# Pair products in 64-column tiles, and value projections, taps and silu inside their own group's softmax and weight phase

## The chip, the cores and the metric

The kernel runs on 8 cores of one Trainium2 chip, each core with its own half of one of four sequences. The metric is device time in microseconds of the slowest core. Before the change the median of 3 runs is 301.71 us (300.83 to 301.79).

## The reference

One decoder layer on x of shape 4 x 256 x 256 (batch, tokens T, width 256). Only its first part, the attention, is touched:

```python
q = silu_conv(h @ Wq, cq); k = silu_conv(h @ Wk, ck)       # 16 heads of 128, causal conv of 4 taps, then silu
v = silu_conv(h @ Wv, cv); w = l2norm(silu_conv(h @ Ww, cv))
g = log_sigmoid(h @ Wf1 @ Wf2); beta = sigmoid(h @ Wb)
for t in range(T):                                          # per head
    Sk = Sk * exp(g_t) + outer(k_t, beta_t * w_t)
    a  = softmax(scale * (q_t @ Sk))
    Sv = Sv * exp(g_t)[:, None] + outer(beta_t * w_t, v_t)
    o_t = a @ Sv
o = rmsnorm(o) * norm_w * sigmoid(h @ Wg1 @ Wg2 + bg2)
x1 = layernorm(x + o @ Wo)
```

Behind it stand an expert layer chosen by token number, a mixture of 2 of 6 experts, and two more layer norms. They are not changed.

## The kernel before

Everything is float32. The 16 heads are worked in G = 4 groups (h = 0 to 3) of NS = 4 heads, so that a tile has 128 partitions and N = 4 x 256 = 1024 columns. The recurrence over t is not run step by step: it is cut into LEVELS = 8 levels. At level l the tokens are blocks of 2u with u = 2^(l-1), and each block's left half acts on its right half through decays that are products along the block.

Each engine has its own program, written out by hand in order, and engines meet only at semaphores that count. `body(h, ...)` of each engine is one group. One group has four stretches:

- **Levels.** For l = 1 to 8 TensorE runs `a_level(l+1)` (the pair products of left keys and right queries, four matmuls of 128 x 128 with 128 columns, one for each head), `t_level(l+1)` (four transposes of the decayed suffixes), `s_level(l)` (four matmuls that make the logits of the level) and `piece(ORDER[l])`, half a kind of the next group's projections. VectorE runs `mask(l+1)`, which multiplies the pair products by a block mask while it takes them out of PSUM, `scale(l)`, and `dve_taps` of the next group's piece l-1 (six operations: three taps for each of two heads). ScalarE keeps and gathers the parts of the decays, copies the transposes (`copy_rt`) and makes the first tap of a piece (`act_tap`). GpSimd multiplies the decays of the levels (`update`) and adds scaled logits (`add`).
- **Softmax.** The logits are transposed (line 758), VectorE takes row maxima, ScalarE the exponentials, and the probabilities are transposed back (line 767). Between these stand `piece(2 * T_V)` and four `pe_value_step`, the two halves of the next group's value projection.
- **Weights.** `near_tiles` (line 781) and the two matmuls behind it (lines 808 and 812) make weights for k = 0 to 8. Near ones have a stationary of 64 columns and write partitions 0 to 63 and 64 to 127 in turn. VectorE picks them with `copy_predicated` (line 1329) one behind the other; TensorE waits for these where it reuses a bank: k = 4 to 7 for the pick k-4 (counted from the diagonal), k = 8 for the fifth pick. Behind k = 5 `values` transposes the values (line 635). On VectorE the taps of the first half of the next group's values stand behind the third pick, those of the second half between `qk_product` and `qk1_product` behind the last pick. ScalarE takes `act_silu` of W, the values, K and Q, then copies values (`act_values`, line 982), near weights (line 1124), level seven (line 1127) and the cross weights (line 1130), loads its exp table (line 1131) and makes the norm of the next w (`act_logs`, `act_exps`).
- **Outputs.** Outputs (lines 827 and 830), the product with Wo of the group before (line 661), `diagonal(h+1)`, `bw_product(h+1)` (line 1220), which the next group's GpSimd chain begins with, and the norm.

The first group's projections stand ahead of all this in the order of `FIRST`, values last; the fourth group projects nothing. The projection pieces share two banks, J[0] and J[1]. SyncE issues the loads in order: weights of a kind for group h + 2 when group h + 1 has used them, and the mixture's weights (2259 KB, over the attention's weights) when the last projection is done and the third group's outputs are made.

Of the kernel before, what the change touches and what calls it, by code (L numbers as in the profile page):

```python
# [31 lines left out]
P = 128  # L32
# [55 lines left out]
CONV_PIECES = 8  # L88
PIECES = 12
ORDER = (0, 1, 2, 3, 4, 5, 8, 9, 10, 11, 6, 7)  # L90
# [8 lines left out]


# [39 lines left out]
def build(nc, a):  # L140
# [140 lines left out]

    def compact(t, l):
        return t.rearrange("p (n h) -> p n h", h=1 << (l - 1))
# [22 lines left out]
    proj = sem("projected")  # L306
    y0 = sem("first_tap")
# [149 lines left out]
    FIRST_DONE = [max(FIRST.index(2 * k), FIRST.index(2 * k + 1)) + 1 for k in range(6)]  # L457
# [3 lines left out]
    def _(sp):  # L461
# [34 lines left out]
        for which in sorted(range(6), key=lambda k: FIRST_DONE[k]):  # L496
            sp.wait_ge(proj, FIRST_DONE[which])
            load_kind(1, which)
# [4 lines left out]
        def body(h, par, n, last, ahead):  # L503
# [3 lines left out]
            if ahead:  # L507
                for which in sorted(range(6), key=kind_done):
# [16 lines left out]
        sp.dma_start(ctx_sb, a["w_ctx"]).then_inc(d_tail[1], 16)  # L525
        sp.wait_ge(ln_x, LN_BLOCKS)
# [4 lines left out]
    def pe_piece(pe, h, i, bank=None):  # L531
# [4 lines left out]
        elif i < 2:  # L536
            if h > 0:
                pe.wait_ge(cvt, 3 * HP * (CONV_PIECES * h - 1 + i))
            if i == 1 and h > 2:
                pe.wait_ge(wo_a, h - 2)  # L540
        elif i < 6 or h == 0:
            pe.wait_ge(cvt, 3 * HP * (CONV_PIECES * h + i - 1))
        elif i < CONV_PIECES:
            pe.wait_ge(sgd, 4 * h + i - 3)
        elif i < CONV_PIECES + 2:
            pe.wait_ge(cvt, 3 * HP * (CONV_PIECES * h + i - 3))
        else:
            pe.wait_ge(sgd, 4 * h + i - CONV_PIECES - 1)
# [14 lines left out]
    def pe_value_step(pe, h, n):  # L563
        i, which = 2 * T_V + 1, T_V
        if n == 0:
            pe.wait_ge(d_w[which], 16 * (h + 1))
            pe.wait_ge(sgd, 4 * h + i - 3)
        j, c = n // DC, n % DC
        o = which * KIND_COLS + (c * NS + HP + j) * P
        mm = nc.tensor.matmul(J[1][:, j * T:(j + 1) * T], wts[:, o:o + P], x_t[:, c * T:(c + 1) * T],  # L570
                              start=(c == 0), stop=(c == DC - 1))
        if n == HP * DC - 1:
            mm.then_inc(proj, 1)
# [3 lines left out]
    def _(pe):  # L577
# [67 lines left out]
        pe.wait_ge(d_cst, 32)  # L645
        keep_warm(7)
# [28 lines left out]
        def body(h, par, n, last, ahead):  # L675
# [7 lines left out]
            def wo_pieces():  # L683
                if not last:
                    pe.wait_ge(cvt, 3 * HP * CONV_PIECES * (h + 2))
# [3 lines left out]
            def a_level(l):  # L689
# [5 lines left out]
                for b in range(NS):  # L695
                    mm = nc.tensor.matmul(out[:, b * P:(b + 1) * P], left_stationary(keys, kl_t, b, l),  # L696
                                          right_of_batch(queries, b, l), start=True, stop=True)
# [63 lines left out]
            piece(2 * T_V)  # L761
# [3 lines left out]
            for i in range(NBLK):  # L765
# [24 lines left out]
            for k, l in enumerate(W_ORDER, 1):  # L790
# [24 lines left out]
                if k == 5:  # L815
# [127 lines left out]

    def act_silu(act, h, par, which):
        act.wait_ge(cvt, 3 * HP * (CONV_PIECES * h + 2 * (which + 1)))
# [39 lines left out]
    def _(act):  # L985
# [32 lines left out]
        for i in range(CONV_PIECES, PIECES):  # L1018
            first_sigmoid(i)
        first_tap(6)  # L1020
# [6 lines left out]
        first_tap(7)  # L1027

        def body(h, par, n, last, ahead):
# [67 lines left out]
            if not last:  # L1097
                nc.scalar.preload_act_table_set("sigmoid_and_others")
                for i in range(CONV_PIECES, PIECES):
# [556 lines left out]
```

## Time and profile before

| what | value |
|---|---|
| median of 3 runs | 301.71 us |
| profiled execution, its time | 301.62 us |
| span of its slowest core (core 0) | 299.8 us |
| spans of the other cores | 295.6 to 298.1 us |
| TensorE busy | 276.5 us, 92% |
| VectorE busy | 214.6 us, 72% |
| ScalarE busy | 198.5 us, 66% |
| GpSimd busy | 148.8 us, 50% |

The engines are named PE (matmul), PEld (weight load of TensorE), DVE (VectorE), ACT (ScalarE), POOL (GpSimd) and SP (SyncE). A row of a timeline is the start in us, the time from the first start to the last end in us, engine, line, operation, output and inputs by the program's names, shape, and the number of machine instructions. A float32 matmul of the program is two of them. Idle time in front and what ended it stand in brackets at the end of a row. A matmul's end is that of its pipeline, so neighbouring rows overlap: the time that a step takes of the engine is the difference of two starts.

### The profile page before, as it was taken

How to read it: one execution, taken by the hardware profiler on the slowest of the kernel's cores; microseconds unless marked ns; L12 is line 12 of the kernel's file. 1: busy time of each engine (PE TensorE's matmuls, PEld its weight loads, DVE VectorE, ACT ScalarE, POOL GpSimd, SP SyncE). 2: the span in 40 equal slices, each digit the busy share in tenths (PEclk: the TensorE clock that was granted, in tenths of full speed). 3: DMA queues.
4: the chain of work that ended last, by engine and by line, in shares of the span. 5: the costliest groups of instructions: out<-in, count | busy, mean ns of one | idle time of the engine just before them, and what ended most of it. 6: DMA issues, size and time to landing. Idle time of an engine off the chain costs nothing. (4 is left out here: it accounts for less than half of the span.)

```text
span 299.8 us, 6363 instructions; the slowest of 8 cores (295.6 to 299.8 us)
## 1 busy us (share of the span) xinstructions
PE 276.5 (92%) x2428; PEld 240.9 (80%) x2428; DVE 214.6 (72%) x456; ACT 198.5 (66%) x352; POOL 148.8 (50%) x123
## 2 busy tenths in 40 slices
PE   6999799999999899999999999999987898999593
PEld 5687678998878799978879998888876797878492
DVE  1387579995789999767989996699845655544552
ACT  1278989848879986687987848889863627023160
POOL 0004079931795994339499841595998350000000
PEclk9999999999999999999999999999999799999869
DMA  7967572222203222130030000003840000000000
GB/s 171 313 190 189 142 212 71 72 70 72 72 3 71 72 64 69 45 104 5 2 141 0 2 1 0 4 2 118 233 189 2 0 4 0 0 2 1 0 1 17
DMA packets 6254, 20.45 MB, mean 68 GB/s; under 512 B 832, under 2 KB 1360, under 8 KB 5968
## 3 DMA queue, kind: packets, MB, share of 16 engines
q1 hardware_dynamic: 6224, 20.05, 22.9%
q8 instruction: 19, 0.31, 0.4%
q14 instruction: 11, 0.09, 0.1%
HBM read 19.90 MB, written 0.15 MB: 67 GB/s over the span
## 5 line engine op out<-in xcount | busy, mean ns | idle before, releaser
L1187 DVE SCALAR_TENSOR_TENSOR pre<-j,taps_t,pre 128x255 f32<-128x255 f32 (+2 forms) x192 | 77.5, 472 | 15.7 <-ACT pre L941 15.7
L555 PE MATMUL j<-x_t,wts 128*128 128x256 f32 x232 | 57.3, 392 | 4.7 <-DVE pre L1187 2.9
L555 PEld LDWEIGHTS j<-x_t,wts 128*128 128x128 f32 x232 | 43.6, 196 | 14.4 <-issue 9.0
L1533 POOL TENSOR_TENSOR s_t<-s_t,tm_t 128x512 f32<-128x512 f32 x28 | 36.1, 1291 | 22.5 <-DVE tm_t L1273 22.4
L941 ACT ACTIVATE pre<-j,taps_t 128x256 f32<-128x256 f32 x64 | 26.8, 476 | 13.6 <-PE j L555 13.6
L1552 POOL TENSOR_TENSOR ap_t<-a_t,lev 128x512 f32<-128x512 f32 x16 | 21.1, 1340 | 27.5 <-ACT a_t L1109 27.5
L733 PE MATMUL s<-am_t,rt_t 128*128 128x128 f32 x224 | 29.7, 276 | 0.8 <-DVE am_t L1256 0.4
L1273 DVE TENSOR_TENSOR tm_t<-s,lev 128x512 f32<-128x512 f32 x28 | 19.3, 689 | 13.2 <-PE s L733 13.2
L733 PEld LDWEIGHTS s<-am_t,rt_t 128*128 128x128 f32 x224 | 27.4, 192 | 1.5 <-DVE am_t L1256 1.2
L1569 POOL TENSOR_TENSOR sm<-sm 128x2 f32<-128x2 f32 (+1 forms) x3 | 2.0, 656 | 51.3 <-DVE sm L1392 51.3
L1069 ACT ACTIVATE rt_t<-t 128x512 f32<-128x512 f32 x28 | 16.4, 585 | 15.5 <-PE t L714 15.5
L696 PEld LDWEIGHTS m<-pre,ap_t 128*128 128x128 f32 x192 | 24.6, 191 | 1.7 <-issue 1.0
L696 PE MATMUL m<-pre,ap_t 128*128 128x128 f32 x192 | 25.4, 275 | 0.0
L1510 POOL TENSOR_TENSOR lev<-lev 128x512 f32<-128x512 f32 x20 | 24.8, 1239 | 0.0
L1502 POOL TENSOR_TENSOR lev<-lev 128x512 f32<-128x512 f32 x20 | 22.9, 1144 | 0.0
L1485 POOL TENSOR_TENSOR pre<-pre,beta_b 128x1024 f32<-128x1024 f32 x4 | 11.4, 2845 | 22.8 <-ACT rt_t L965 22.3
L1041 ACT ACTIVATE lev<-lev 128x1024 f32<-128x1024 f32 x20 | 22.4, 1122 | 0.0
L1077 ACT ACTIVATE a_t<-lev 128x512 f32<-128x512 f32 x24 | 15.3, 638 | 6.5 <-POOL lev L1510 5.4
L1256 DVE TENSOR_TENSOR am_t<-m,cst 128x512 f32<-128x512 f32 x24 | 16.4, 683 | 1.8 <-issue 0.9
L992 ACT ACTIVATE ap_t<-pre 128x512 f32<-128x512 f32 x24 | 15.1, 630 | 3.7 <-PE m L696 3.7
L946 ACT ACTIVATE pre<-pre 128x1024 f32<-128x1024 f32 x16 | 16.2, 1054 | 0.1
L1510 POOL TENSOR_TENSOR lev<-bw_t,pre 128x512 f32<-128x512 f32 x4 | 6.1, 1518 | 19.9 <-DVE bw_t L1220 19.9
(207 smaller groups left out, 594.1 us busy)
## 6 DMA issues: line engine op xcount, KB each, us to landing
wts<-in_w_proj SPq DMA_DIRECT2D x16, 512.0 KB, 4.3
wts<-in_w_mix SPq DMA_DIRECT2D x1, 2259.0 KB, 11.7
wts<-in_w_low SPq DMA_DIRECT2D x8, 256.0 KB, 2.7
beta_b<-beta_scratch SPq DMA_DIRECT2D x4, 512.0 KB, 5.1
wo_t<-in_w_o SPq DMA_DIRECT2D x4, 512.0 KB, 8.6
pre<-in_w_ctx SPq DMA_DIRECT2D x1, 1024.0 KB, 9.8
cst<-in_consts SPq DMA_DIRECT2D x1, 608.0 KB, 10.3
lev<-in_w_setup SPq DMA_DIRECT2D x1, 272.0 KB, 6.3
```

The costliest lines, as they stand in the source:

```text
L555: mm = nc.tensor.matmul(out, wts[:, o:o + P], x_t[:, c * T:(c + 1) * T], start=(c == 0), stop=(c == DC - 1))
L696: mm = nc.tensor.matmul(out[:, b * P:(b + 1) * P], left_stationary(keys, kl_t, b, l), right_of_batch(queries, b, l), start=True, stop=True)
L733: mm = nc.tensor.matmul(out[:, b * P:(b + 1) * P], buf(rt_t, l)[:, b * P:(b + 1) * P], buf(am_t, l)[:, b * P:(b + 1) * P], start=True, sto ...
L941: nc.scalar.activation(pt(par, which)[:, s * T:(s + 1) * T], J[i % 2][:, j * T:(j + 1) * T], ACT.Copy, scale=tap_col(h, s, which, TAPS - 1 ...
L1041: nc.scalar.activation(kept_pair(l, u), kept_pair(l - 1, u), ACT.Copy).then_inc(kpt, 1)
L1069: nc.scalar.activation(buf(rt_t, l), TP[l % 2][:, :], ACT.Copy).then_inc(rts, 1)
L1187: nc.vector.scalar_tensor_tensor(y[:, n:T], J[i % 2][:, j * T:(j + 1) * T - n], tap_col(h, s, which, TAPS - 1 - n), y[:, n:T], ALU.mult, A ...
L1273: nc.vector.tensor_tensor(compact(buf(tm_t, l), l), compact(SP_[l % 2][:, :], l), decay, ALU.mult).then_inc(sms, 1)
L1502: nc.gpsimd.tensor_tensor(halves(p_of(par, l), u)[:, :, 1, :], hp[:, :, 1, :], hp[:, :, 0, u - 1:u].to_broadcast([P, N // (2 * u), u]), AL ...
L1510: nc.gpsimd.tensor_tensor(halves(q_of(par, l), u)[:, :, 0, :], halves(qv, u)[:, :, 0, :], hp[:, :, 1, u - 1:u].to_broadcast([P, N // (2 * ...
L1533: nc.gpsimd.tensor_tensor(dst, dst, src, ALU.add).then_inc(sas, 1)
L1552: nc.gpsimd.tensor_tensor(compact(ap_t[:, k % APS * HALF:(k % APS + 1) * HALF], l), right(a_t[:, :], l), p_right(par, l), ALU.mult).then_i ...
```

## The change

The pair products of levels 2 to 7 are made in two tiles of 64 columns for each head. The mask reads the 256 columns twice, once for each half. The value pieces of a group are projected in its own softmax phase. Their first tap of half 0 is made by VectorE, that of half 1 by ScalarE, and their other taps stand between VectorE's operations of the softmax and weight phase. The silu of the values goes behind those of K and Q, `values` behind k = 7 instead of k = 5, the copy of level seven from ScalarE to VectorE. Value weights of the next group are loaded when a group has used its own, and the mixture's weights are loaded at the end of the last group's weight phase.

```diff
-CONV_PIECES = 8
-PIECES = 12
-ORDER = (0, 1, 2, 3, 4, 5, 8, 9, 10, 11, 6, 7)
+CONV_PIECES = 6
+PIECES = 10
+ORDER = (0, 1, 2, 3, 4, 5, 8, 9, 10, 11)
+PT = 64
+    def left_tile(t, b, q, l):
+        o = b * P + q * PT
+        return buf(t, l)[:, o:o + PT]
+    def right_tile(t, b, q, l):
+        n = PT >> (l - 1)
+        return right_of_batch(t, b, l)[:, q * n:(q + 1) * n, :]
-    FIRST = [0, 1, 2, 3, 8, 4, 9, 5, 10, 11, 6, 7]
+    FIRST = [0, 1, 2, 3, 8, 4, 9, 5, 10, 11]
+            if not last:                                   # SyncE
+                sp.wait_ge(vpd, 2 * h + 2)
+                load_kind(h + 1, T_V)
             if h == G - 2:
                 sp.wait_ge(proj, PIECES * G)
                 sp.wait_ge(sgd, 4 * G)
-                sp.wait_ge(o_d, 2 * (G - 1))
-                sp.dma_start(wts[:, 0:X_COLS], a["w_mix"]).then_inc(d_tail[2], 16)
...
+        sp.wait_ge(vpd, 2 * G)
+        sp.wait_ge(w7s, G)
+        sp.dma_start(wts[:, 0:X_COLS], a["w_mix"]).then_inc(d_tail[2], 16)
-    def pe_value_step(pe, h, n):
+    def pe_value_step(pe, h, half, n):
         if n == 0:
+            pe.wait_ge(d_w[T_V], 16 * (h + 1))
+            if h < G - 1:
+                pe.wait_ge(sgd, 4 * (h + 1) + 3 + half)
+            else:
+                pe.wait_ge(vct, 3 * HP * (2 * h - 1 + half))
+                if half:
+                    pe.wait_ge(wo_a, h - 1)
...
                 for b in range(NS):                        # a_level
+                    if l == LEVELS:
...
+                    else:
+                        for q in range(2):
+                            mm = nc.tensor.matmul(out[q * PT:(q + 1) * PT, b * PT:(b + 1) * PT], left_tile(kl_t, b, q, l),
+                                                  right_tile(queries, b, q, l), start=True, stop=True)
-            piece(2 * T_V)                                 # behind the transposed logits
+            for n in range(HP * DC):
+                pe_value_step(pe, h, 0, n)
-                if i in VALUE_STEPS and not last:
-                    pe_value_step(pe, h + 1, VALUE_STEPS.index(i))
+                if i in VALUE_STEPS:
+                    pe_value_step(pe, h, 1, VALUE_STEPS.index(i))
-            if last:
-                keep_warm(2, out=WB[0])
-                if k == 5:
+                if k == 7:
                     values(h, par)
-        first_tap(6)                                       # ScalarE, ahead of group 0
-        first_tap(7)
+            act_value_tap(act, h, par)                     # behind the copy of the probabilities
             nc.scalar.preload_act_table_set("silu_and_others")
             if not last:
                 act_silu(act, h + 1, nxt, T_W)
-                act_tap(act, h + 1, nxt, 2 * T_V, ORDER.index(2 * T_V))
-            act_silu(act, h, par, T_V)
-            if not last:
                 act_silu(act, h + 1, nxt, T_K)
                 act_silu(act, h + 1, nxt, T_Q)
-                act_tap(act, h + 1, nxt, 2 * T_V + 1, ORDER.index(2 * T_V + 1))
+            act_silu(act, h, par, T_V)
             act_values(act, h)
-            nc.scalar.activation(wd_t[0:P // 2, :]..., WB[7]..., ACT.Copy).then_inc(w7s, 1)
-        dve_taps(dve, 0, 0, 2 * T_V + 1)                   # VectorE, ahead of group 0
+            dve_value_first(dve, h, par)                   # behind the row maxima
+            dve_value_taps(dve, h, par, 0, (1,))
             dve.wait_ge(at_d, 2 * h + 1)
             nc.vector.tensor_copy(a_t[:, 0:HC], MP[0][:, :]).then_inc(ats[0], 1)
             scaled_probs(AP_VECTOR[0], 0)
+            dve_value_taps(dve, h, par, 0, (2,))
...
-                if k == 3 and not last:
-                    dve_taps(dve, h + 1, nxt, 2 * T_V)
+                if k == 2:
+                    dve_value_taps(dve, h, par, 0, (3,))
+                    dve_value_taps(dve, h, par, 1, range(1, TAPS))
+            dve.wait_ge(w_d, 9 * h + 8)
+            nc.vector.tensor_copy(wd_t[0:P // 2, :]..., WB[7]...).then_inc(w7s, 1)
             if not last:
                 qk_product(h + 1, nxt)
-                dve_taps(dve, h + 1, nxt, 2 * T_V + 1)
                 qk1_product(h + 1, nxt)
```

`dve_value_first` is two `tensor_scalar` from PSUM, `dve_value_taps` the same operation as `dve_taps` on its own counters, `act_value_tap` the same as `act_tap`.

## Rows read from the trace of the kernel before

**Rows 1.** Timeline of TensorE: pair products and transposes of one level of group 2

```profile
163.28 1.05 PE L696 MATMUL m<-pre,ap_t 128*128 128x128 f32 x8
164.17 0.60 PE L714 MATMUL t<-cst,a_t 128*128 128x128 f32 x4
```

**Rows 2.** Windows: length, PE, PEld, DVE, ACT, POOL busy, clock, DMA; one level

```profile
161.55:165.50 3.95, 3.95 (x30) 3.74 (x29) 3.63 (x8) 3.42 (x7) 3.53 (x4) 1.00 0.00 0
```

**Rows 3.** Timeline of VectorE: taps of two levels of group 1

```profile
101.12 2.42 DVE L1187 SCALAR_TENSOR_TENSOR pre<-j,taps_t,pre 128x255 f32<-128x255 f32 x6
...
104.65 2.42 DVE L1187 SCALAR_TENSOR_TENSOR pre<-j,taps_t,pre 128x255 f32<-128x255 f32 x6
```

**Rows 4.** Timeline of TensorE: weight phase of group 2, k = 0 to 6

```profile
190.49 1.15 PE L781 MATMUL s<-a_t,bw_t 128*64 128x64 f32 x32 [0.34 <-ACT a_t L1109]
...
192.35 2.07 PE L781 MATMUL t<-ap_t,lev 128*64 128x32 f32 x64
194.22 2.07 PE L781 MATMUL s<-ap_t,lev 128*64 128x32 f32 x64
196.21 1.09 PE L635 MATMUL m<-cst,pre 128*128 128x128 f32 x8
197.24 1.13 PE L781 MATMUL t<-ap_t,bw_t 128*64 128x32 f32 x32
```

**Rows 5.** Timeline of ScalarE ahead of group 0: first tap of the values

```profile
30.76 0.84 ACT L941 ACTIVATE pre<-j,taps_t 128x256 f32<-128x256 f32 x2 [0.47 <-PE j L555]
```

**Rows 6.** Timeline of VectorE: weight phase and outputs of group 2

```profile
188.88 0.69 DVE L1309 COPY a_t<-m 128x512 f32<-128x512 f32 x1 [2.26 <-PE m L767]
...
193.59 0.76 DVE L1329 COPY_PREDICATED ws_t<-msk,t 128x256 f32<-128x256 uint8 x1 [0.38 <-PE t L781]
...
194.87 2.41 DVE L1187 SCALAR_TENSOR_TENSOR pre<-j,taps_t,pre 128x255 f32<-128x255 f32 x6
...
205.37 1.22 DVE L1220 TENSOR_TENSOR bw_t<-pre,rt_t 128x1024 f32<-128x1024 f32 x1
```

**Rows 7.** Timeline of ScalarE: weight phase of group 2

```profile
197.34 1.09 ACT L982 ACTIVATE vc_t<-m 128x512 f32<-128x512 f32 x2 [0.33 <-PE m L635]
199.25 1.28 ACT L1124 ACTIVATE wd_t<-ws_t 64x512 f32<-64x512 f32 x2 [0.82 <-DVE ws_t L1329]
...
201.05 0.58 ACT L1130 ACTIVATE wx_t<-s 128x512 f32<-128x512 f32 x1
201.65 1.28 ACT L1131 ACT_TABLE_LOAD   x1
```

**Rows 8.** Timelines: where softmax, outputs and decayed weights begin in the groups

```profile
71.00 1.04 PE L758 MATMUL t<-cst,s_t 128*128 128x128 f32 x8
...
92.34 1.22 DVE L1220 TENSOR_TENSOR bw_t<-pre,rt_t 128x1024 f32<-128x1024 f32 x1
...
126.49 1.04 PE L758 MATMUL t<-cst,s_t 128*128 128x128 f32 x8
...
144.94 0.61 PE L827 MATMUL m<-vc_t,wd_t 128*128 128x128 f32 x4
...
184.29 1.04 PE L758 MATMUL t<-cst,s_t 128*128 128x128 f32 x8
...
232.08 1.06 PE L758 MATMUL t<-cst,s_t 128*128 128x128 f32 x8 [1.71 <-DVE s_t L1298]
...
248.87 0.68 PE L827 MATMUL m<-vc_t,wd_t 128*128 128x128 f32 x4 [1.36 <-ACT wx_t L1130]
```

**Rows 9.** Windows of all engines: levels of group 3

```profile
210.68:232.08 21.40, 18.01 (x145) 16.23 (x143) 13.29 (x22) 13.59 (x23) 20.27 (x18) 1.00 0.43 140
```

**Rows 10.** Windows of TensorE alone: length, busy, clock; softmax of group 3

```profile
235.00:236.00 1.00, 1.00 (x6) 0.50 0.00 0
```

**Rows 11.** DMA issues: size and us to landing; first reader of the load on VectorE

```profile
wts<-in_w_mix SPq DMA_DIRECT2D x1, 2259.0 KB, 11.7
...
263.30 0.15 DVE L1417 CAST sm<-wts 128x1 uint32<-128x1 f32 x1
```

More of the change, by code:

```diff
@@ L451, in build @@
     block = block.__enter__()
-    FIRST = [0, 1, 2, 3, 8, 4, 9, 5, 10, 11, 6, 7]
+    FIRST = [0, 1, 2, 3, 8, 4, 9, 5, 10, 11]
+    STEADY = (T_W, T_K, T_Q, T_G, T_S)
     FIRST_BANK = {8: TP[0], 9: TP[1], 10: SP_[0], 11: SP_[1]}
     which_of = lambda i: i // 2
-    FIRST_DONE = [max(FIRST.index(2 * k), FIRST.index(2 * k + 1)) + 1 for k in range(6)]
+    FIRST_DONE = {k: max(FIRST.index(2 * k), FIRST.index(2 * k + 1)) + 1 for k in STEADY}
     @block.sync
@@ L495, in _ @@
         load_beta(0)
-        for which in sorted(range(6), key=lambda k: FIRST_DONE[k]):
+        for which in sorted(STEADY, key=lambda k: FIRST_DONE[k]):
             sp.wait_ge(proj, FIRST_DONE[which])
@@ L507, in body @@
             if ahead:
-                for which in sorted(range(6), key=kind_done):
+                for which in sorted(STEADY, key=kind_done):
                     sp.wait_ge(proj, PIECES * (h + 1) + kind_done(which))
                     load_kind(h + 2, which)
+            if not last:
+                sp.wait_ge(vpd, 2 * h + 2)
+                load_kind(h + 1, T_V)
             if h == G - 2:
@@ L645, in _ @@
         pe.wait_ge(d_cst, 32)
+        pe.wait_ge(sgd, 2)
         keep_warm(7)
@@ L942, in act_tap, with act_value_tap @@
                                  scale=tap_col(h, s, which, TAPS - 1)).then_inc(y0, 1)
+    def act_value_tap(act, h, par):
+        act.wait_ge(vpd, 2 * h + 2)
+        for j in range(HP):
+            s = HP + j
+            nc.scalar.activation(pt(par, T_V)[:, s * T:(s + 1) * T], J[1][:, j * T:(j + 1) * T], ACT.Copy,
+                                 scale=tap_col(h, s, T_V, TAPS - 1)).then_inc(vfa, 1)
     def act_silu(act, h, par, which):
-        act.wait_ge(cvt, 3 * HP * (CONV_PIECES * h + 2 * (which + 1)))
+        if which == T_V:
+            act.wait_ge(vct, 3 * HP * (2 * h + 2))
+        else:
+            act.wait_ge(cvt, 3 * HP * (CONV_PIECES * h + 2 * (which + 1)))
         nc.scalar.activation(pt(par, which), pt(par, which), ACT.Silu).then_inc(vsl if which == T_V else sil, 1)
@@ L1017, in _ @@
         first_tap(5)
-        for i in range(CONV_PIECES, PIECES):
+        for i in range(8, 12):
             first_sigmoid(i)
-        first_tap(6)
         nc.scalar.preload_act_table_set("silu_and_others")
@@ L1098, in body @@
                 nc.scalar.preload_act_table_set("sigmoid_and_others")
-                for i in range(CONV_PIECES, PIECES):
+                for i in range(8, 12):
                     act_sigmoid(act, h + 1, nxt, i, ORDER.index(i))
@@ L1173, in _, with dve_value_first, dve_value_taps @@
                                  ACT.Gelu, bias=b1_sb[0:fn, ch:ch + 1]).then_inc(fge, 1)
+    def dve_value_first(dve, h, par):
+        dve.wait_ge(vpd, 2 * h + 1)
+        for j in range(HP):
+            nc.vector.tensor_scalar(pt(par, T_V)[:, j * T:(j + 1) * T], J[0][:, j * T:(j + 1) * T],
+                                    tap_col(h, j, T_V, TAPS - 1), None, ALU.mult).then_inc(vfd, 1)
+    def dve_value_taps(dve, h, par, half, taps):
+        done = 3 * HP * (2 * h + half)
+        for n in taps:
+            for j in range(HP):
+                s = half * HP + j
+                y = pt(par, T_V)[:, s * T:(s + 1) * T]
+                if n == 1:
+                    dve.wait_ge(vfa if half else vfd, HP * (h + 1))
+                else:
+                    dve.wait_ge(vct, done + HP * (n - 2) + j + 1)
+                nc.vector.scalar_tensor_tensor(y[:, n:T], J[half][:, j * T:(j + 1) * T - n],
+                                               tap_col(h, s, T_V, TAPS - 1 - n), y[:, n:T],
+                                               ALU.mult, ALU.add).then_inc(vct, 1)
     def dve_taps(dve, h, par, i, taps=range(1, TAPS)):
@@ L1227, in first_logits @@
                                         bw_t[:, half * HC:(half + 1) * HC], ALU.mult).then_inc(s0s, 1)
-        for i in range(2 * T_Q, 2 * T_V + 1):
+        for i in range(2 * T_Q, 2 * T_Q + 2):
             dve_taps(dve, 0, 0, i)
```

47 lines of the change are left out of this document (25 added, 22 removed).

## Prediction

> **What bounds the kernel now.** I read the page first (TensorE busy 92% of the span), then the timelines of all engines over one level, one weight phase and the last group, then windows over the same stretches. In a level of groups 0 to 2 TensorE has no gap: 3.95 us busy of 3.95, with VectorE at 3.63, POOL at 3.53 and ScalarE at 3.42 right under it [rows 2]. So a level is TensorE's, but only down to what VectorE needs: where it does not wait, six taps, a mask and a scale follow each other every 3.53 us [rows 3]. The last group projects nothing, and there POOL bounds the levels: busy 20.27 of 21.40 us, in one run that starts with the product of w and its norm on VectorE (I call it bw, line 1220) [rows 9]. The weight phase is three chains side by side (products on TensorE, picks on VectorE, copies on ScalarE) that meet at the outputs and at bw.
>
> Stage lengths, all from [rows 8]: from the transposed logits (line 758) to bw it is 21.34 us in group 0 and 21.08 in group 2; from there to the outputs (line 827) 18.45 in group 1 and 16.79 in group 3. What the change does to these four differences and to the levels is the sum.
>
> **Part 1, pair products.** A level's four products take 164.17 - 163.28 = 0.89 us [rows 1]. After, they are 8 products of 64 x 64, 16 machine instructions. The nearest row is the k = 0 product, 64-column tiles with 64 moving columns that alternate between the two halves of the partitions as the new ones do: with k = 1 behind it, 64 instructions take 192.35 - 190.49 = 1.86 us, and the next 64 take 1.87: 0.029 each, 0.47 for 16 [rows 4]. Going from full tiles to 64-column tiles and back isn't free: from 194.22 to 197.24 stand 64 tile instructions and the 8 of `values`, 3.02 us, where 1.87 plus eight of 0.111 (0.89, [rows 1]) make 2.76. The pair of switches costs 0.26 [rows 4]. A level has one pair, since `t_level` in front of it and behind it is full width. So a level's products go from 0.89 to 0.73: 0.16 saved. The other end is 0.42 (switches hidden), and if the halves did not overlap it would be 0.94 + 0.26, a loss of 0.31; I take 0.16 because the row has the same shapes and the same alternation.
>
> The Trainium skill ("TensorEngine Tiling (Array Packing)", Key Properties) says that changing the tiling mode drains the engine; by that rule the saving is the 0.16 of the rows and the trace agrees, with 0.26 for a pair. By its table of speedups (The Problem, up to 2x for a dimension up to 64) alone, the level would save half of 0.89, 0.45.
>
> The mask reads the same 512 elements per partition, 256 of PSUM twice; I take it at nothing. Six levels of each group change (2 to 7). Group 1's second-to-sixth count (the first waits for VectorE's outputs), 5 x 0.16 = **-0.8**. Group 2: 6 x 0.16 = **-0.95**. Group 3: POOL bounds it [rows 9], so 0. VectorE's idle time falls from 0.32 to 0.16 a level [rows 2], so it does not take the end yet.
>
> **Part 2, the start.** The values' two pieces leave the time ahead of group 0. ScalarE there waits 0.47 and works 0.84 for the first tap [rows 5]; behind it in its queue stand the silu of Q, two table loads and the norm that bw waits for, so bw comes 1.3 earlier. POOL's first decays and ScalarE's gathers, which group 0's first levels wait for, follow bw. After three levels TensorE bounds again, and three or four levels save 0.16: **-1.8** with both. Bounds: -1.3 and -2.6 (if group 0 then runs at VectorE's pace). The load of the residual, which VectorE's first mask waits for, is issued behind fewer weights, so it moves forward with the rest.
>
> **Part 3, values in their own weight phase.** TensorE's instructions stay what they were in groups 0 to 2. VectorE's: two first taps and two taps go ahead of its copy of the probabilities, where it idles 2.26 us [rows 6]; four of 0.4 fit. No row has a `tensor_scalar` of this shape; from nothing to 0.47 each it stays covered. Two more taps ahead of the other scaled probabilities delay those by about 0.4, which the wait before pick 2 swallows (0.38, [rows 6]).
>
> Then the place that costs: eight taps between picks 2 and 3. Six take 2.41 [rows 6], eight 3.2. In group 2's times: pick 2 starts at 193.59 and lasts 0.76, taps to 197.55, pick 3 to 197.9. k = 7 waits for pick 3, because it reuses its bank, so TensorE waits some 0.9 for it. `values` now stands behind k = 7: k = 7 from 198.0 takes 1.05, `values` starts at 199.1 instead of 196.21 [rows 4]. The silu of the values, released by the last tap at 197.55, is done in time. ScalarE's copy of the values started 1.13 behind `values`, so it now starts at 200.25, and in its queue follow 1.05 for it, 1.28 for the near weights and 0.6 for the cross weights (level seven, 0.5, is gone): the table load starts at 203.15 instead of 201.65 [rows 7]. From the table load to bw it is 205.37 - 201.65 = 3.72, the load and the four operations of the norm. So bw is 1.5 late in group 2; VectorE, which lost six taps from ahead of bw, just idles there. In group 0 the same count gives 1.1, because `values` stood later there; I take bw at 22.5 behind the logits' transposes in both: 22.5 - 21.34 = **+1.15** and 22.5 - 21.08 = **+1.4** (in front of group 3, where POOL's run starts with bw, so all of it counts).
>
> Group 1 had lost time in its weight phase already, and TensorE is full from its outputs on, so there the start of the outputs decides. After, they wait for the cross weights, 203.15 + 0.05 - 184.29 = 18.9, take 18.8: 18.8 - 18.45 = **+0.35**.
>
> Group 3 now has the value work that it did not have: half 0 (8 instructions of 256 columns, twice 0.111 each, 1.8) fills TensorE's waits on the row maxima. From there it is the same order of work as in group 2, with 18.9 to the outputs; ScalarE has no sigmoids and one table load less in front of it, so I take 18.75: 18.75 - 16.79 = **+1.95**. Everything behind the outputs is a chain of TensorE, ScalarE and VectorE that moves as a whole.
>
> Bounds of the four together (4.85): 2.5, if the taps between the picks take no more of the chain than the six that stood behind pick 3 did; 6.6 with the clock of rival 2.
>
> Costs taken at nothing: value weights are loaded some 50 us ahead of use. The mixture's weights are issued near 248 and take 11.7, so they land near 260; their first reader is at 263.30 and moves back with the rest [rows 11]. If that cover of 3 to 5 us is gone, VectorE's expert masks wait by as much.
>
> **Sum.** -1.8 - 0.8 - 0.95 + 1.15 + 1.4 + 0.35 + 1.95 = +1.3. The profiled execution took 301.62 (span 299.8, 1.8 around it), so 302.9; it lies 0.1 under the median of 301.71, and I say **302.8**, 0.4% slower. I call 0.3% (0.9 us) what a measurement of this kernel can tell from no change.
>
> **Rivals.**
> 1. *Switches are hidden, the other side.* The weight load of the next tile covers the drain inside a level, where one operation's inputs are long ready. A level then saves 0.42 and would need 3.53, which is VectorE's pace [rows 2, 3]. Group 0 -2.6, group 1 -1.55, group 2 -2.1, and +4.85 stays: -1.4, **300.3**. It decides from 0.25 saved a level on. For it: these products are 16 in a row with all inputs there. Against it: the three switches of the weight phase each show their part [rows 4].
> 2. *The clock falls in group 3's outputs.* Behind a wait of 1.71 before the transposed logits the granted clock was 0.50 [rows 8, 10], the lower level of 1.2 GHz. Now TensorE waits about 1.2 for pick 3 and 2.1 for the cross weights. If it falls there, 3.4 us at half clock come onto outputs and Wo product, which run without a gap: +1.7, **304.5**. Against it: the one wait of 1.36 there now [rows 8] had no such effect.
> 3. *The weight phase hides the taps.* If VectorE reaches pick 3 by 197, TensorE does not wait and only the move of `values` is left: the four terms are 2.5 to 3.5, and the time **300.7 to 301.6**. For it: I counted every operation at its full step. Against it: eight taps in one place are longer than any wait of this phase.
> 4. *The halves do not overlap*, so the change doesn't bring shorter products: 15 levels lose 0.31 instead of gaining 0.16, +7, **310**. The k = 0 row speaks against it.
>
> **How the numbers follow.** Forecast (301.8 to 303.8) 0.46; rival 1 0.22; rival 3 0.14; rival 2 0.14; rival 4 0.04. Under 300.8 is faster: most of rival 1 and some of rival 3, 0.26. From 300.8 to 302.6 is no change: the rest of these and the forecast's lower part, 0.33. Above: 0.41. The range 300.0 to 304.6 leaves out rival 4 and parts of rivals 1 and 2, about 0.2.
>
> **What would show it.** Starts of line 696 and line 714 of one level 0.73 apart (0.47 for rival 1, 1.2 for rival 4); levels of group 2 every 3.79. First pair product of group 0 some 3 us earlier. VectorE with eight taps in one run behind pick 2 and TensorE waiting at line 808 for VectorE, line 1329; the outputs waiting for line 1130. From line 758 to bw 22.5 in groups 0 and 2. Group 3: 18.75 from line 758 to the outputs, and a granted clock of 1.00 there. The prediction is wrong if TensorE does not wait for pick 3, or if bw comes earlier than now.

## The result, and where the time went

The changed kernel takes 303.46 us (median of 6 runs, 303.08 to 304.14). The kernel before, run beside it, takes 301.75 (6 runs, 300.61 to 302.11). The ratio is 1.0086, with a 95% interval of 1.0059 to 1.0114: the change costs time, if less than 2%. 302.8 was forecast, in a range of 300.0 to 304.6. In some executions of most kernels here, before among them, the cores of one die usually take 15 to 23 us longer at a lower clock; no median or ratio in this text contains them.

The clock and the span of every core come first. This is the view by core of the kernel after:

```profile
core 0: 300.7 us, clock 0.982
core 1: 300.5 us, clock 0.987
...
core 7: 302.1 us, clock 0.977
```

Cores 1 and 3 (300.5 and 300.8 us) have the highest clock, 0.987; the others have 0.977 to 0.983. On the page of the profile, TensorE is busy 271.1 us with 2616 instructions, where before had 276.5 with 2428: it has less to do, and the program takes longer. To see what it is, the span is cut at the points of [rows 8]. The table is read from the TensorE and VectorE timelines of all eight cores, in us; "before" and "after" are the values of most cores, in the first row the medians of eight cores that spread over 3 us (30.4 to 33.2 before, 27.1 to 30.0 after). "Outputs" is line 856 of the changed kernel (827 before), "logits" line 788 (758 before), bw line 1272 (1220 before).

| stage | before | after | difference |
|---|---|---|---|
| first projection to first pair product, group 0 | 32.0 | 28.7 | -3.3 |
| first pair product to logits, group 0 | 30.80 | 32.38 | +1.6 |
| logits of group 0 to logits of group 1 | 55.07 | 55.80 | +0.7 |
| group 1 to group 2 | 57.60 | 57.28 | -0.3 |
| group 2 to group 3 | 47.61 | 48.82 | +1.2 |
| logits to outputs, group 3 | 16.5 | 18.48 | +2.0 |
| outputs to end | 50.70 | 52.4 on six cores, 50.9 and 50.7 on cores 1 and 3 | +1.7 or at most 0.2 |
| inside them: logits to bw, groups 0, 1, 2 | 20.93, 22.59, 20.94 | 22.15, 22.20, 22.15 | +1.2, -0.4, +1.2 |
| logits to outputs, group 1 | 18.25 | 18.63 | +0.4 |

The loss is in three weight phases, those that lead to the bw of groups 1 and 3 and to the last outputs, and in the tail; the +1.6 behind the first pair product is less a loss than a part of the -3.3 above it that did not last.

**A level.** TensorE in group 0 of the kernel after, core 0; columns are start, duration, engine, line:

```profile
53.24 1.89 PE L575 MATMUL j<-x_t,wts 128*128 128x256 f32 x8
55.06 0.69 PE L726 MATMUL m<-pre,ap_t 128*64 128x64 f32 x16
55.67 0.66 PE L744 MATMUL t<-cst,a_t 128*128 128x128 f32 x4
...
57.06 1.25 PE L575 MATMUL j<-x_t,wts 128*128 128x256 f32 x5
```

The products take 55.67 - 55.06 = 0.61 us in the place of the 0.89 of [rows 1], but each neighbour of the tiles lost 0.06 to 0.09: the level lasts 57.06 - 53.24 = 3.82 against 3.95 [rows 2], 0.13 less. The forecast had 0.73 for the step and 0.16 for the level.

**The weight phase.** VectorE, TensorE and ScalarE in the last group, core 7, cut to the operations that hand on to each other:

```profile
240.82 3.17 DVE L1224 SCALAR_TENSOR_TENSOR pre<-j,taps_t,pre 128x253 f32<-128x253 f32 x8
243.91 0.43 DVE L1386 COPY_PREDICATED ws_t<-msk,t 128x256 f32<-128x256 uint8 x1
244.49 1.12 PE L837 MATMUL t<-ap_t,lev 128*64 128x64 f32 x16 [0.76 <-DVE ws_t L1386]
245.53 1.09 PE L659 MATMUL m<-cst,pre 128*128 128x128 f32 x8
246.66 1.09 ACT L1021 ACTIVATE vc_t<-m 128x512 f32<-128x512 f32 x2 [1.57 <-PE m L659]
247.63 1.27 ACT L1159 ACTIVATE wd_t<-ws_t 64x512 f32<-64x512 f32 x2
248.93 0.60 ACT L1162 ACTIVATE wx_t<-s 128x512 f32<-128x512 f32 x1
249.67 0.68 PE L856 MATMUL m<-vc_t,wd_t 128*128 128x128 f32 x4 [2.15 <-ACT wx_t L1162]
```

Eight taps stand in one run behind pick 2. Pick 3 waits for them, TensorE waits 0.76 for pick 3 ahead of k = 7, `values` stands behind k = 7, and ScalarE then makes three copies in a row before the outputs may start, 2.15 us after TensorE ran dry. TensorE's wait for pick 3 in this group is 0.75 to 0.80 on seven cores and 0.48 on core 0; in groups 1 and 2 it is 0.57 to 0.60 on most cores, in group 0 between 0 and 0.47. The chain of waits of the same core runs through the same operations, with gaps of up to 0.2 us between them (start, length, what):

```profile
241.03 2.26 DVE pre L1224 x7
...
244.00 0.35 DVE ws_t L1386
...
244.49 1.12 PE t L837 x16
245.60 1.04 PE m L659 x8
...
246.66 1.09 ACT vc_t L1021 x2
247.75 0.51 ACT wd_t L1159
...
248.93 0.61 ACT wx_t L1162
...
249.67 0.68 PE m L856 x4
```

**The tail.** Windows of core 7 around the outputs (bounds, then length, busy PE, PEld, DVE, ACT, POOL, granted clock, DMA share, GB/s):

```profile
248.00:250.00 2.00, 0.33 (x3) 0.36 (x4) 0.97 (x2) 1.93 (x4) 0.00 (x0) 1.00 0.67 208
250.00:252.00 2.00, 2.00 (x16) 2.00 (x15) 0.00 (x0) 1.27 (x2) 0.00 (x0) 0.71 1.00 361
252.00:254.00 2.00, 2.00 (x11) 2.00 (x11) 0.69 (x1) 0.16 (x1) 0.00 (x0) 0.50 0.96 398
```

and of core 1:

```profile
250.00:252.00 2.00, 2.00 (x20) 2.00 (x20) 0.11 (x1) 1.40 (x2) 0.00 (x0) 1.00 1.22 361
```

Behind the wait of 2.15 the granted clock falls to 0.50, the level of 1.2 GHz, on six cores. On cores 1 and 3, with the same wait and the same mixture weights in flight, it stays at 1.00, and only there is the tail 50.8 and not 52.4. This is the second rival's mechanism.

The kernel before has such a fall too, at another place: 0.50 in the softmax of group 3 [rows 10], on all eight cores. TensorE waits there for the logits and then for the exponentials (1.71 and 1.04 us on core 0). In the kernel after, the first wait is still 1.71 us long, the value projection stands in the second, and on all eight cores the granted clock stays at 1.00 until the outputs (core 7 from 233 to 237 us, for one). So one fall went and another came, and the 16.5 us of before from the logits to the outputs already hold a slow stretch: the last experiment has 16.2 there with the clock at 1.00.

### The profile page after: what moved, and what is told of

Same layout as the page of the kernel before. It is cut to its first block and busy times, and to the rows that moved or that the text cites. A ratio compares the mean times of both kernels' runs of the same rounds, so it can differ in the third digit from the quotient of the medians.

```text
span 302.1 us, 6741 instructions; the slowest of 8 cores (298.9 to 302.1 us)
## 1 busy us (share of the span) xinstructions
PE 271.1 (90%) x2616; PEld 229.3 (76%) x2616; DVE 218.5 (72%) x468; ACT 193.8 (64%) x340; POOL 151.9 (50%) x123
## 5 line engine op out<-in xcount | busy, mean ns | idle before, releaser
L1239 DVE SCALAR_TENSOR_TENSOR pre<-j,taps_t,pre 128x255 f32<-128x255 f32 (+1 forms) x144 | 58.1, 473 | 13.8 <-ACT pre L970 13.8
L575 PE MATMUL j<-x_t,wts 128*128 128x256 f32 x192 | 47.4, 392 | 5.1 <-DMA wts<-in_w_proj 3.0
L1593 POOL TENSOR_TENSOR s_t<-s_t,tm_t 128x512 f32<-128x512 f32 x28 | 35.8, 1278 | 21.6 <-DVE tm_t L1327 21.3
L575 PEld LDWEIGHTS j<-x_t,wts 128*128 128x128 f32 x192 | 35.9, 195 | 13.1 <-issue 9.0
L970 ACT ACTIVATE pre<-j,taps_t 128x256 f32<-128x256 f32 x48 | 20.0, 471 | 14.4 <-PE j L575 14.4
L1545 POOL TENSOR_TENSOR pre<-pre,beta_b 128x1024 f32<-128x1024 f32 x4 | 15.7, 3926 | 25.2 <-DMA beta_b<-beta_scratch 24.8
L1106 ACT ACTIVATE rt_t<-t 128x512 f32<-128x512 f32 x28 | 16.5, 590 | 14.7 <-PE t L744 14.7
L1562 POOL TENSOR_TENSOR lev<-lev 128x512 f32<-128x512 f32 x20 | 22.6, 1130 | 0.0
L1224 DVE SCALAR_TENSOR_TENSOR pre<-j,taps_t,pre 128x255 f32<-128x255 f32 (+2 forms) x48 | 19.7, 479 | 0.1
L744 PE MATMUL t<-cst,a_t 128*128 128x128 f32 x96 | 15.7, 286 | 3.8 <-ACT a_t L1114 2.4
L726 PEld LDWEIGHTS m<-pre,ap_t 128*64 128x64 f32 x384 | 13.1, 137 | 7.3 <-issue 5.1
L594 PE MATMUL j<-x_t,wts 128*128 128x256 f32 x64 | 17.2, 383 | 0.0
```

Source lines behind the costliest of these rows:

```text
L575: mm = nc.tensor.matmul(out, wts[:, o:o + P], x_t[:, c * T:(c + 1) * T], start=(c == 0), stop=(c == DC - 1))
L594: mm = nc.tensor.matmul(J[half][:, j * T:(j + 1) * T], wts[:, o:o + P], x_t[:, c * T:(c + 1) * T], start=(c == 0), stop=(c == DC - 1))
L970: nc.scalar.activation(pt(par, which)[:, s * T:(s + 1) * T], J[i % 2][:, j * T:(j + 1) * T], ACT.Copy, scale=tap_col(h, s, which, TAPS - 1 ...
L1224: nc.vector.scalar_tensor_tensor(y[:, n:T], J[half][:, j * T:(j + 1) * T - n], tap_col(h, s, T_V, TAPS - 1 - n), y[:, n:T], ALU.mult, ALU. ...
L1239: nc.vector.scalar_tensor_tensor(y[:, n:T], J[i % 2][:, j * T:(j + 1) * T - n], tap_col(h, s, which, TAPS - 1 - n), y[:, n:T], ALU.mult, A ...
L1562: nc.gpsimd.tensor_tensor(halves(p_of(par, l), u)[:, :, 1, :], hp[:, :, 1, :], hp[:, :, 0, u - 1:u].to_broadcast([P, N // (2 * u), u]), AL ...
```

## Experiments

Eight kernels ran, in two groups of four. Beside the first four, before takes 300.77 (median of 21 runs); beside the others, 301.18 (20 runs). Before took 301.75 beside the changed kernel, so differences of medians between the groups are uncertain by about 1 us; the ratios, each to the before that ran beside it, are the better measure. "After" is the changed kernel.

### The pair products alone, on the kernel before

```diff
-    matmul(out[:, b*P:(b+1)*P], left_stationary(keys, kl_t, b, l), right_of_batch(queries, b, l))
+    if l == LEVELS: ... as before
+    else:
+        for q in range(2):
+            matmul(out[q*PT:(q+1)*PT, b*PT:(b+1)*PT], left_tile(kl_t, b, q, l), right_tile(queries, b, q, l))
```

> The kernel before with the 64-column pair products and their mask alone. Theory (the products pay, the value move costs): a level is 3.82 us as after instead of 3.95, some five levels in each of groups 0 to 2 count, the weight phases stay as before (line 758 to bw 20.9 in groups 0 and 2, outputs of group 3 at 16.5): 1.9 us less than before, 299.8. Rival (the products as such, with two switches of the array's tiling in each level, bring nothing or cost): 301.7 or more.

Measured: 300.06 us, ratio 0.9974 (0.9953 to 0.9995). The levels gain what they gain in after: from bw to the logits 32.92 instead of 33.30 in group 0, 33.64 instead of 34.15 in group 1. But from the logits to bw group 0 became longer, 22.59 instead of 20.93 on seven of eight cores. TensorE, VectorE and POOL of core 0:

```profile
77.67 0.63 PE L796 MATMUL s<-ap_t,lev 128*64 128x32 f32 x15
79.06 1.64 PE L796 MATMUL s<-ap_t,lev 128*64 128x32 f32 x49 [0.76 <-issue]
82.84 2.36 POOL L1503 TENSOR_TENSOR pre<-pre,beta_b 128x1024 f32<-128x1024 f32 x1
83.44 2.84 DVE L1224 TENSOR_TENSOR tm_t<-pre 128x1024 f32<-128x1024 f32 x1
```

and the same instructions on core 7:

```profile
78.61 0.63 PE L796 MATMUL s<-ap_t,lev 128*64 128x32 f32 x15
79.45 1.64 PE L796 MATMUL s<-ap_t,lev 128*64 128x32 f32 x49 [0.21 <-issue]
83.79 3.50 POOL L1503 TENSOR_TENSOR pre<-pre,beta_b 128x1024 f32<-128x1024 f32 x1
83.82 1.25 DVE L1224 TENSOR_TENSOR tm_t<-pre 128x1024 f32<-128x1024 f32 x1
```

In the middle of k = 4, behind the same 15 instructions, TensorE stands still for nothing that the profile shows, 0.76 us on core 0 and 0.21 on core 7. With 0.76 the picks and k = 6 are late, VectorE's product of q and k begins 0.6 behind POOL's product with the betas instead of together with it, and takes 2.84 instead of 1.25. Core 7 has 21.3 from the logits to bw, the others 22.6. In the kernel before, the same stall sits in group 1:

```profile
137.68 1.58 PE L781 MATMUL s<-ap_t,lev 128*64 128x32 f32 x46 [0.65 <-issue]
```

It is there on all eight cores of before (0.37 to 1.03), and group 1's phase in before (22.59) is the one that was long. In this kernel it sits in group 0 on all cores, whose phase is 1.66 longer on seven of them; group 1's phase falls from 22.59 to 20.9 to 21.0 on the four cores that have no such stall in it. So the levels gain some 0.4 to 0.8 in each of three groups, the longer phase of group 0 takes most of it back, and 0.26%, 0.8 us, is left of the 1.9 expected. What the stall is, and whether the number of instructions moves it, stays open. Its length alone does not decide either: two cores of the last experiment both have 0.21; on one POOL's product begins 0.04 ahead of VectorE's, which takes 1.25 (phase 21.34), on the other 0.06 ahead, and VectorE's takes 3.38 (22.59). What is measured is which of the two products is held up; that the stall decides this is likely, and not tested.

### After, with full-width products

The edit is the first one backwards, on after.

> The kernel after with full-width pair products, so the value move alone. Theory: the products' 1.9 us are missing on top of the whole change, 305.2, with line 758 to bw at 22.1 in groups 0 and 2, outputs of group 3 at 18.5 and the lower clock in the last group's outputs on most cores. Rival (the two parts hurt each other, since shorter levels leave VectorE and POOL behind): no more than 303.5, as the whole change.

Measured: 305.54 us, ratio 1.0161 (1.0126 to 1.0197), 2.1 above after. The stages are 32.76 in group 0 (after 32.38), 56.29 (55.80), 57.98 (57.28), and 48.9, 18.49 as in after. The value work by itself costs 1.6%, 4.8 us, and the tiles win back 2.1 to 2.3 of them, in groups 0 to 2 alone (0.38, 0.49 and 0.70 by stage). On the kernel before they won only 0.8: here no phase from the logits to bw is longer with them by more than 0.1. The granted clock falls at the outputs here too, on four of eight cores.

### After, with filler products in the wait before the last outputs

```diff
             if not last:
                 w_norms(h + 1)
+            else:
+                keep_warm(9, out=J[0])
```

> The kernel after with nine idle matmuls (18 instructions, 2.0 us, into a bank that nobody reads) on TensorE where the last group waits 2.15 us for the cross weights. Theory (TensorE's wait there is what the granted clock falls for): granted clock 1.00 in the last group's outputs on all cores, from the outputs to the end 50.7 us instead of 52.4, the slowest core 1.0 to 1.7 less than after, 302.2. Rival (the clock falls for another reason, such as the mixture's weights that are loaded just then): clock 0.50 there as now, 303.5.

Measured: 302.57 us, ratio 1.0057 (1.0035 to 1.0078), 0.9 below after; the two intervals overlap, so what this run shows is the clock, and not by how much the time falls. The granted clock is 1.00 from 228 to 260 us on all eight cores, and from the outputs to the end it takes 49.4 to 50.7 on seven of them. Core 0 of this kernel:

```profile
248.00:250.00 2.00, 2.00 (x20) 2.00 (x20) 0.58 (x1) 0.93 (x2) 0.00 (x0) 1.00 1.26 298
250.00:252.00 2.00, 2.00 (x11) 1.77 (x11) 0.96 (x3) 0.89 (x3) 0.00 (x0) 1.00 0.65 271
```

The DMA share is as high as where after had 0.50, so the load is not what takes the clock; TensorE's wait is: with it filled no core falls. The wait does not make the fall certain. In the four kernels that keep it at 2.15 us (after, full-width products, two taps left out, doubled products) the clock fell at the outputs on 6, 4, 6 and 4 of eight cores; with the wait of 1.36 or 1.46 in the other kernels it fell on none. Core 3 needed 51.9, and its windows name a second place, behind the wait for the second layer norm (2.94 to 2.95 us in before, in after and in the kernels without fillers there):

```profile
280.00:284.00 4.00, 2.74 (x12) 2.35 (x12) 1.60 (x4) 0.72 (x2) 0.44 (x1) 0.55 0.01 2
284.00:288.00 4.00, 4.00 (x20) 4.00 (x20) 2.84 (x15) 2.59 (x6) 0.00 (x0) 0.50 0.00 0
```

### After, with two of the taps left out

```diff
-                    dve_value_taps(dve, h, par, 1, range(1, TAPS))
+                    dve_value_taps(dve, h, par, 1, (1,))
```

Taps 2 and 3 of half 1 of the values are not added, in every group; four instead of eight taps stand between picks 2 and 3.

> The kernel after with the second and third tap of the values' half 1 left out in every group (4 of the 8 taps between picks 2 and 3, 1.56 us of VectorE; the values are then not the reference's). Theory A (the taps between the picks hold TensorE at k = 7): pick 3 comes before k = 6 ends, k = 7 follows k = 6 at once, line 758 to bw 22.1 becomes 21.5 and the outputs of group 3 18.5 becomes 17.9; in all 2.3 us less than after, 301.2. Theory B (the place of the values' transposes and ScalarE's copies behind k = 7 make the delay, the taps hide): the same stage lengths as after, 303.3.

Measured: 301.9 us, ratio 1.0028 (1.0008 to 1.0048), 1.6 below after. The outputs of group 3 start 17.53 behind the logits instead of 18.48, bw follows at 21.4 to 21.5 instead of 22.15 in group 1 and, on six cores, in group 2; in group 0 it comes at 21.4 to 22.2. Core 0, group 0:

```profile
77.28 1.62 DVE L1224 SCALAR_TENSOR_TENSOR pre<-j,taps_t,pre 128x253 f32<-128x253 f32 x4
78.80 0.45 DVE L1386 COPY_PREDICATED ws_t<-msk,t 128x256 f32<-128x256 uint8 x1
80.81 1.12 PE L837 MATMUL t<-ap_t,lev 128*64 128x64 f32 x16
```

TensorE reaches k = 7 without a wait. So the run of eight taps is on the path, as the chain said. But the 1.6 us of taps taken away shorten a phase by 0.75 to 0.95 at most, because then the products before k = 7 end last. In group 0 of core 0, the phase shown, TensorE also stands still for 0.36 at the end of k = 4 for nothing that the profile shows, and bw comes at 22.00. Of the +1.2 of a phase, the taps are the larger part and not all.

### Every tile product twice

```diff
-                        for q in range(2):
+                        for q in (0, 1, 0, 1):
```

> After, with each of the sixteen tile products of a level issued twice in a row (32 instead of 16; the result is the same). It separates what sixteen 64-column products cost by number from what the entry to the tiles and the return to full width cost by themselves. After shows 0.61 us from the first product to the transposes behind it, and 0.15 us of seams before and behind. Theory A (a fixed price per pair of switches of some 0.2 us beside 0.03 us per product): the stretch from the first product to the transposes is 1.05 to 1.12 us, a level 0.47 us longer than after, the 21 levels some 9 us. Theory B (the whole stretch goes by the number of products, the switches cost nothing beyond it): 1.22 us, 0.61 us more per level. Theory C (products of two tiles overlap, or TensorE waits here for something else): under 0.9 us, less than 0.3 us more per level. Which of A and B holds says whether the 0.16 us forecast per level missed by the switches or by the products.

Measured in one run: 309.85 us. Core 0, one level:

```profile
53.63 1.15 PE L726 MATMUL m<-pre,ap_t 128*64 128x64 f32 x32
54.71 0.66 PE L744 MATMUL t<-cst,a_t 128*128 128x128 f32 x4
...
57.92 1.15 PE L726 MATMUL m<-pre,ap_t 128*64 128x64 f32 x32
```

54.71 - 53.63 = 1.08, 0.47 more than the 0.61 of after for 16 more instructions: theory A. The level grew by 57.92 - 53.63 - 3.82 = 0.47 as well. An instruction costs 0.029, as [rows 4] had it, and a pair of switches costs 3.82 - (3.95 - 0.89) - 0.47 = 0.29, where the forecast took 0.26. The time of this one run is 6.4 above after and not the expected 9; by stage it is 1.4, 1.9 and 3.1 in groups 0 to 2, and nothing in the levels of group 3 (48.9 and 18.47 us as in after), where TensorE has room, as [rows 9] says.

### Values behind k = 8, and the cross weights ahead of the values on ScalarE

```diff
 # TensorE
-                if k == 7:
+                if k == 8:
                     values(h, par)
 # ScalarE
-            act_values(act, h)
             ... near weights, cross weights
+            act_values(act, h)
             (table load)
```

> After, with one change of order in the weight phase: TensorE issues the value products behind k=8 instead of behind k=7, and ScalarE copies the near and the cross weights before the values instead of after them. Theory A (outputs wait for ScalarE's last copy, the cross weights, whose place behind the values' copy sets the end; VectorE's eight taps set when k=7 comes): the cross weights are ready some 0.6 us earlier, outputs start 17.9 to 18.1 us behind the logits' transposes instead of 18.5, the beta row follows at 21.5 to 21.7 instead of 22.15, and the sum is 1.5 to 2.4 us less than after, a time of 301.0 to 302.0. Theory B (the values' copy becomes the last one and takes the place of the cross weights'): outputs within 0.2 us of 18.5, the time within 0.5 us of after's. Theory C (the beta row stands behind its own product on GpSimd, whatever the order): outputs earlier, the beta row at 22.1 all the same, and only the last group's 0.6 us is won.

Measured: 299.97 us, ratio 0.9953 (0.992 to 0.9987): this order of the change is 0.5% faster than before, and 3.5 below after (4.0 by the ratios). Outputs start 18.0 behind the logits in groups 0 to 2 and 17.83 in group 3, bw at 21.6. The chain of waits of core 7:

```profile
243.58 0.63 ACT wd_t L1158
...
244.89 0.60 ACT wx_t L1161
245.49 0.99 ACT vc_t L1021 x2
...
246.52 0.71 PE m L856 x4
```

k = 7 and `values` have left the chain. The near weights, which need only picks, go first, while TensorE computes the values beside them; in after ScalarE sat idle in that time (1.57 ahead of line 1021) and had all three copies to make afterwards. VectorE's taps and picks are still on the chain ahead of the copies. Theory A; its 18.0 and 21.6 came out. The fall of the clock at the outputs is gone on all eight cores too (the wait there is 1.46 us instead of 2.15), and with that the time fell by more than the 2.4 us expected at most, which is what the stages give (0.5, 0.7, 0.55 and 0.65). The edit moves two things, TensorE's `values` and ScalarE's copies; which of them gives how much was not separated. The tail still varies between cores, 49.4 to 52.0, by the second place.

### The same, with fillers in two waits

```diff
             if not last:
                 w_norms(h + 1)
+            else:
+                keep_warm(9, out=J[0])
 ...
+        keep_warm(20, out=SP_[0])
         pe.wait_ge(ln_x, 2 * TB)
```

> The order of e6_order, and filler products in two waits of TensorE: nine where it waits for the last group's cross weights, and twenty ahead of the means of the second layer norm, where all kernels so far show an idle 2.9 us and a lower clock behind it on some cores. Theory A (the granted clock is all that differs between cores in the tail, in two places): 1.00 from 228 us to the end on all eight cores, outputs to the end 49.4 us on all of them instead of 49.4 to 52.4, and a time 2 to 3 us below e6_order's, 299 to 300. Theory B (the fillers only move the drop, or delay what waits behind them): one of the stretches stays at or under 0.7, or the tail is 50.7 us on most cores as before the change, and the time is within 1 us of e6_order's less 1.7.

Measured: 299.14 us, ratio 0.9935 (0.9909 to 0.996). The granted clock is 1.00 from 228 to 292 us on seven cores and 0.99 on core 7, and from the outputs to the end all eight cores take 49.0 to 49.1. Core 6 shows what the nine fillers of the first place cost:

```profile
245.39 1.04 PE L659 MATMUL m<-cst,pre 128*128 128x128 f32 x8
246.26 2.17 PE L605 MATMUL j<-cst 128*128 128x128 f32 x18
248.28 0.61 PE L858 MATMUL m<-vc_t,wd_t 128*128 128x128 f32 x4
```

They end 0.4 us after the values' copy, so that the outputs of group 3 start at 18.22 instead of 17.83. Fewer might have done; that was not tried.

### The pair products alone, with fillers

On the first experiment's kernel: `keep_warm(8, out=WB[0])` ahead of group 3's probability transposes, and the same twenty as above.

> Before, with the 64-column tiles and their mask alone (e1_pairs), and filler products in two waits of TensorE: eight ahead of the last group's probability transposes (granted clock 0.52 to 0.63 there in e1_pairs) and twenty ahead of the means of the second layer norm. It leaves the value work where before has it. Theory A (clock in the tail): outputs to the end is 49.4 us on all eight cores instead of 49.4 or 50.7, and the last group's stage from the logits' transposes to the outputs is at most 16.3 us; the time is 298.3 to 299.3, 0.985 to 0.993 of before, and under every kernel that moves the value work. Theory B (the slowest core of a run is set by the start, which differs between cores by 3 us, and not by the tail): within 0.5 us of e1_pairs, 299.6 to 300.5.

Measured: 298.29 us, ratio 0.9918 (0.9882 to 0.9953), the lowest median of all. Core 0 without fillers (the first experiment) and with them, the same windows:

```profile
230.00:234.00 4.00, 3.40 (x20) 2.74 (x22) 2.38 (x7) 3.33 (x10) 0.43 (x1) 0.57 0.00 0
280.00:286.00 6.00, 6.00 (x33) 6.00 (x33) 4.06 (x20) 3.71 (x9) 0.00 (x0) 0.57 0.01 1
```

```profile
230.00:234.00 4.00, 3.97 (x33) 3.42 (x30) 2.65 (x6) 2.61 (x9) 0.00 (x0) 1.00 0.00 0
280.00:286.00 6.00, 5.76 (x47) 5.14 (x47) 4.39 (x22) 4.18 (x12) 0.00 (x0) 1.00 0.00 1
```

All eight cores take 49.1 to 49.2 from the outputs to the end, and 16.2 to the outputs in group 3: theory A. With clocks equal, moving the value work in its better order still stands at 299.14 against 298.29 without it; the two intervals overlap, so which of them is faster is open. The fillers alone, on the kernel before, were not tried; here they take the ratio from 0.9974 to 0.9918, more than the tiles' own 0.0026.

## The prediction, step by step

The forecast said slower by 0.4%; measured is 0.9% (0.6 to 1.1). The reason given for the weight phases is the one that the runs show; the fall of the clock, one of the largest terms, was left out of the sum. The forecast's terms were formed on core 0, whose weight phases of groups 0, 2 and 3 were 0.1 to 0.4 longer than on the other cores of before.

- **The start**, forecast -1.8: -3.3 until the first pair product and +1.6 behind it are -1.7. Right, and by the terms named: bw of group 0 came 1.3 earlier (29.45 to 28.13 behind the first projection, medians), and from it to the logits 33.30 became 32.90, -0.4 where 0.5 was forecast. The first pair product itself came 3.3 earlier, most of which the levels gave back, since they wait for what follows bw.
- **The levels.** The mechanism was right, the size was off: 0.13 a level, since a pair of switches costs 0.29 and not 0.26. The count failed too, by less. The forecast gave group 1 five levels, -0.8 (-0.65 at 0.13); there from bw to the logits 34.15 became 33.65, -0.5. On TensorE of group 1, counted from transposes to transposes, three levels of 3.95 shortened to 3.82; the one ahead of them is 5.18 us long before and 5.17 after, and there TensorE waits for VectorE's taps, 0.99 us before and 1.11 after, so the saving became idle time. Those behind them, 3.08 and 2.12 long, have no tiles at all or a full-width product. For group 2 six levels at 0.13 make -0.8, and from the outputs of group 1 to the logits of group 2 it is -0.7, not -0.95: there it is the size alone.
- **bw**, forecast 22.5 in groups 0 and 2, and so +1.15 and +1.4: 22.15, which is +1.2 and +1.2 on most cores, +0.8 and +1.1 on core 0, from which the terms were worked out. The 22.5 was 0.35 too long. The term that was off is TensorE's wait for pick 3: forecast 0.9, it was 0.17 in group 0 and 0.36 in group 2 of core 0, about 0.6 in group 2 of the other seven.
- **Outputs of group 1**, forecast +0.35: +0.4.
- **Outputs of group 3**, forecast 18.75 and +1.95: 18.48 and +2.0 (+1.7 on core 0). Right, by way of the taps, k = 7, `values` and ScalarE's three copies, as it was written.
- **The tail**, forecast 0 with a granted clock of 1.00: this step failed. It was the second rival, given 0.14, and its +1.7 was measured as +1.7 on six cores, the slowest one among them. The wait of 2.1 was in the working; the argument against the rival was one wait of 1.36 without effect [rows 8], shorter than the forecast wait, and it carried more than it could. The row for it, 1.71 us of waiting with 0.50 behind it [rows 8, 10], was the nearer one, though not as near as it reads: behind that wait the clock was 1.00 at first (core 0, 232 to 234 us), and it fell after eight transposes and a second wait of 1.04; the kernel after has the same wait of 1.71 and no fall behind it. The forecast waits too were a pair, for pick 3 and for the cross weights. That the wait is what the clock falls for is shown by the third experiment.
- **Sum.** The terms without the clock make +0.8 where core 0 of before and core 7 of after are compared (the profiled times are 301.62 and 304.14, spans 299.8 and 302.1), against +1.3 forecast; the clock adds 1.5 there. But that compares a slow core of before with one of after. On the cores of the table, the same terms make +1.9, the clock 1.7 more, and the medians over the cores' spans rose by 3.2 (297.4 to 300.6), while the slowest core's time rose by 1.7. The difference is the start: core 0 of before reaches its first pair product 1.2 later than the median core, and why stays open. So that 302.8 came within 0.7 is in part luck.
- **Rival 1** (switches hidden): refuted, 0.61 us and not 0.47, with 0.15 at the seams. Its price was also too low by its own count: five and six levels at 0.42 are 2.1 and 2.5, not 1.55 and 2.1. **Rival 3** (the phase hides the taps): refuted by leaving four taps out, which won up to 0.75 to 0.95 a phase, but it held a part of the truth, since the waits before k = 7 were shorter than counted. **Rival 4** (halves do not overlap): refuted; doubled products cost 0.47 for 16.
- **The mixture's weights**, taken at nothing: issued at 245.12 on core 0 and first read at 264.21 (before: 263.30). Right.

The drain at a change of tiling that the Trainium skill states ("TensorEngine Tiling (Array Packing)", Key Properties) agrees with these traces, in which the pair costs 0.29 us. A speedup of up to 2x by its table (Theoretical Speedup, in the same page) is not reached: 0.89 became 0.61, and 0.76 with the seams.

## What to carry to other kernels

Work moved "into a gap" has to be put where the next engine's order leaves room: here the same value work cost some 3.5 us more or less by whether `values` on TensorE and its copy on ScalarE stood ahead of copies that could be made sooner or behind them, and that turned a loss into a small gain. Some 2.4 of it are the stages; the rest fits the clock, which with the shorter wait fell on no core at the outputs. Where a change adds a wait to TensorE, look at the granted clock behind it on every core; with the tiles alone, filler products in two waits gave 0.56%, and the tiles themselves 0.26%. A saving per level counts only in the levels in which that engine has no idle time, so list the levels one by one.

## What the runs showed of the hardware that was not expected

- TensorE's stall without a releaser (0.37 to 1.03 us in group 1 of before, 0.21 to 1.04 in group 0 with 64-column products alone) sits in another group in another kernel and differs between the cores of one run. The phases that hold it are up to 1.7 us longer; that it is the cause was not tested.
- VectorE and POOL hold each other up. The same product of VectorE takes 1.25 us beside POOL's 3.50 when the two begin 0.03 apart, or 2.84 beside 2.36 when POOL's begins 0.6 ahead; 0.06 ahead was enough on another core (3.38 beside 2.35). In after POOL's product takes 4.44 beside two of VectorE's.
- The clock does not fall on all cores alike: with the same wait of 2.15 us it fell on 20 cores of 32 (eight in each of four kernels).
